# Hybrid transformer block: issuing the first gathers of each routed layer in the stage ahead of it, and routing the second layer inside linear attention

**Trace summary.** The page is one execution under the profiler, slowest core; times in us unless marked ns, Lnnn a source line. Parts: engine busy times, 40 slices in busy tenths (PEclk is TensorE's granted clock), DMA queues, the critical chain, the costliest instruction groups (busy, mean ns, idle before and its releaser), DMA issues. The chain is left out here.

```text
span 1739.8 us, 33733 instructions
## 1 busy us (share of the span) xinstructions
PE 1593.1 (92%) x12444; PEld 1236.1 (71%) x12444; DVE 1181.4 (68%) x2402; ACT 901.0 (52%) x1944; POOL 637.1 (37%) x401
## 2 busy tenths in 40 slices
PE   4999999999999999999999999999869978557899
PEld 3777777777777777777777777777647766455677
DVE  7766667776667777666777766677455785568467
ACT  4666666667666666766666676666431103213110
POOL 2555334445333444533344453333145002043600
PEclk8999999999999999999999999999988999858899
DMA  3000000000000000000000000000501000030201
GB/s 90 6 6 11 6 6 6 6 6 13 16 6 6 12 6 6 20 9 5 6 12 6 6 12 16 6 6 12 133 16 46 1 10 1 2 97 8 53 7 43
DMA packets 49534, 32.22 MB, mean 19 GB/s; under 512 B 11617, under 2 KB 48225, under 8 KB 49121
## 3 DMA queue, kind: packets, MB, share of 16 engines
q1 hardware_dynamic: 47072, 25.37, 5.5%
q0 software_dynamic: 2304, 4.72, 1.1%
HBM read 21.69 MB, written 8.39 MB: 17 GB/s over the span
## 5 line engine op out<-in xcount | busy, mean ns | idle before, releaser
L943 ACT ACTIVATE probs<-S,negmax 128x640 f32<-128x640 f32 (+7 forms) x512 | 380.2, 743 | 358.3 <-DVE negmax L1163 354.9
L1163 DVE TENSOR_REDUCE negmax<-S 128x1 f32<-128x640 f32 (+7 forms) x512 | 386.0, 754 | 234.8 <-PE S L680 214.1
L677 PE MATMUL S<-wide 128*128 128x512 f32 (+3 forms) x1536 | 401.4, 370 | 17.1 <-DVE wide L1048 12.2
L697 PE MATMUL TP<-ident,probs 128*128 128x128 f32 x2304 | 352.5, 280 | 16.5 <-ACT PT L908 12.9
L697 PEld LDWEIGHTS TP<-ident,probs 128*128 128x128 f32 x2304 | 253.1, 140 | 157.6 <-issue 92.7
L1231 POOL TENSOR_TENSOR wide<-KT,wide 64x1024 fp32r<-64x1024 f32 x124 | 302.4, 2439 | 103.4 <-ACT wide L882 89.3
L710 PE MATMUL O<-PT,V 128*64 128x128 f32 x4608 | 307.9, 278 | 0.0
L1094 DVE COPY PT<-TP 128x512 f32<-128x512 f32 (+3 forms) x384 | 201.5, 552 | 126.3 <-PE TP L697 124.2
L677 PEld LDWEIGHTS S<-wide 128*128 128x128 f32 x1536 | 253.3, 192 | 47.5 <-issue 23.8
L710 PEld LDWEIGHTS O<-PT,V 128*64 128x64 f32 x4608 | 246.3, 136 | 20.2 <-issue 5.4
L1224 POOL TENSOR_TENSOR wide<-QT,wide 64x1024 fp32r<-64x1024 f32 x62 | 147.3, 2375 | 303.3 <-ACT wide L882 275.3
(11 more groups left out here) (260 smaller groups left out, 1975.5 us busy)
## 6 DMA issues: line engine op xcount, KB each, us to landing
wqk<-wqk_in SPq DMA_DIRECT2D x34, 128.0 KB, 2.1
table<-xn_f SPq DMA_DIRECT2D x8, 512.0 KB, 3.5
w<-w_in SPq DMA_DIRECT2D x8, 512.0 KB, 8.6
wu<-wu_in SPq DMA_DIRECT2D x33, 64.0 KB, 2.0
X<-x_in SPq DMA_DIRECT2D x4, 512.0 KB, 5.7
table<-weights_f SPq DMA_DIRECT2D x8, 256.0 KB, 2.7
out<-X SPq DMA_DIRECT2D x8, 256.0 KB, 2.3
keylow<-keyrow_in SPq DMA_DIRECT2D x2, 512.0 KB, 5.8
```

The lines of the kernel that those rows point to most:

```text
L677: nc.tensor.matmul(S[h][:, a * P:b * P], Q2[:, u, h, i * P:(i + 1) * P], part[:, u, h, a * P:b * P], start=part is KH, stop=part is KL and ...
L697: last = nc.tensor.transpose(TP[n % 2][:, (k - a) * P:(k - a + 1) * P], probs[:, h, pi % 2, k * P:(k + 1) * P], ident[:, :])
L943: nc.scalar.activation(probs[:, h, i % 2, 0:w], S[h][:, 0:w], ACT.Exp, bias=negmax[:, i % 2, h:h + 1], accum_out=rowsum[:, u, i, h:h + 1]) ...
L1163: nc.vector.tensor_reduce(out=negmax[:, i % 2, h:h + 1], in_=S[h][:, 0:(i + 1) * P], op=ALU.max, axis=AX.X, negate=True).then_inc(max_read ...
```

**Timings so far.**

| quantity | us |
|---|---|
| median of 3 runs | 1740.69 |
| the profiled execution's own time | 1741.59 |
| its span in the trace | 1739.8 |

**Computes.**

```python
x = x + attn_a(layernorm(x), w_q, w_k, w_v, w_u, b_u)   # causal softmax, 16 heads of 64
x = x + ffn(layernorm(x), ...)
x = x + attn_b(layernorm(x), w_qkv, w_proj, b_proj)     # linear attention, 16 heads of 8
x = x + ffn(layernorm(x), ...)

def attn_b(x):          # per head
    q, k = relu(q), relu(k)
    z = 1 / (einsum(ksum, q) + eps)
    return (einsum(einsum(v, k), q) * z) @ w_proj.T + b_proj

def ffn(x):             # 64 experts, 6 per token, CAP = 48 slots per expert
    scores = sigmoid(x @ router_weight.T)
    top_idx = top_k(scores + expert_bias, 6)
    probs = top_scores / sum(top_scores)
    # the first CAP tokens of each expert take its slots, in token order
    y = gelu(xs @ w1) @ w2                  # xs: token rows gathered by slot
    out = zeros.at[token_of].add(y * probs)
    return out + gelu(x @ sw1.T) @ sw2.T    # the shared expert
```

**Change tried.** Five things are changed. The first three gathers of each routed layer are issued by GpSimd at the end of the stage ahead (`pool_gather`), behind the stores of the table. `rows` and `hid` are allocated once; `hid` is zeroed in causal attention, whose QT and KT now lie in it, and not again. In causal attention the slot products stand one shared-expert step earlier on TensorE, and VectorE adds the last two shared-expert tiles. The constants of linear attention and of the second router are loaded during the first `routed`, which also aggregates its layer-norm statistics tile group by tile group. `layernorm`, `router` and `experts` are removed: linear attention routes batch b-1 during its own batch b with the `Route` methods, with four lists of 128 x 512 in place of one of 128 x 2048, and computes the shared expert at its end.

```diff
+        self.idx_ready = sem(f"idx_ready_{tag}")
...
     def dve_pick(self, dve, r):
         found = self.first[:, r * 8:(r + 1) * 8]
         self.link(dve, self.nc.vector.max(found, self.keys[:, :]))
-        self.link(dve, self.nc.vector.match_replace(self.keys[:, :], found, self.keys[:, :], -1.0))
+        if r < CAP // 8 - 1:
+            self.link(dve, self.nc.vector.match_replace(self.keys[:, :], found, self.keys[:, :], -1.0))
...
+    def dve_keep_lists(self, dve, b):
+        at = 2 * b * CAP
+        self.link(dve, self.nc.vector.tensor_copy(self.both[:, at:at + CAP], self.first[0:E, :]))
+        self.link(dve, self.nc.vector.tensor_copy(self.both[:, at + CAP:at + 2 * CAP], self.first[E:, :]))
...
+    def pool_gather(self, pool, rows, table, gather_idx, gathered):
+        pool.wait_ge(self.idx_ready, 1)
+        pool.wait_ge(self.xn_stored, 16 * B)
+        pool.wait_ge(self.w_stored, 16 * B)
+        for n in range(GS):
+            pool.nop(nofuse=True)
+            self.nc.gpsimd.indirect_dma_start(out=rows[:, n, :], out_offset=None, in_=table,
+                                              in_offset=bass.IndirectOffsetOnAxis(ap=gather_idx[:, n:n + 1], axis=0))\
+                .then_inc(gathered[0], 16)
...
+        self.nc.vector.tensor_scalar(gather_idx[:, :], self.slot_tok[:, :], float(T), None, ALU.add).then_inc(self.idx_ready, 1)
...
+        rows = sb("rows", [P, NS, TW])
+        hid = sb("hid", [P, 2, GE // 2, 2 * P])
+        gathered = [[sem(f"gathered{g}_f{n}") for g in range(NE)] for n in range(2)]
...
+        loads = [(wq[:, :], wqB_in), (wkv[:, :], wkvB_in), (wp[:, :], wpB_in), (bp[:, :], bpB_in),
+                 (headmask[:, :], headmask_in), (rw[:, :], rw_in), (eb[:, :], eb_in),
+                 (keyrow[0:E, :], keyrow_in[:, 0:GC]), (keyrow[E:, :], keyrow_in[:, GC:N]), (sw1[:, :], sw1_in),
+                 (sw2[:, :, :], sw2_in.rearrange("(k p) c -> p k c", p=P))]
+        routed(nc, X, ident, w1, w2, keylow, table, *slots, mean_var, rstd, shift, None, "f0", rows, hid, gathered[0], loads)
+        attention_b(nc, X, XT, mean_var, rstd, shift, ident, consts, table, slots, rows, gathered[1])
         if stop == "b":
             return store(nc, X, out, sem)
-        experts(nc, X, XT, mean_var, rstd, shift, ident, rw_in, eb_in, w1_in, w2_in, w1, w2, keylow, sw1_in, sw2_in,
-                keyrow_in, table, slots, out)
+        routed(nc, X, ident, w1, w2, keylow, table, *slots, mean_var, rstd, shift, out, "f1", rows, hid, gathered[1])
...
+                if q + 1 < NG:
+                    shared_first(q + 1)
+                if q == NG - 2:
...
+            dve.wait_ge(s_joined, NG - 2)
+            for q in range(NG - 2, NG):
+                xs = X[:, q * GT:(q + 1) * GT, :]
+                dve.wait_ge(s_copied, q + 1)
+                nc.vector.tensor_tensor(xs, xs, shared_out[:, q % 2, :].rearrange("p (t c) -> p t c", t=GT), ALU.add)\
+                    .then_inc(s_joined, 1)
...
+            nc.gpsimd.memset(hid[:, :, :, :], 0.0).then_inc(hid_zeroed, 1)
...
+            for q in range(NG - 2):
...
+            route.pool_gather(pool, rows, table, gather_idx, gathered)
...
-def experts(nc, X, XT, mean_var, rstd, shift, ident, rw_in, eb_in, w1_in, w2_in, w1, w2, keylow, sw1_in, sw2_in,
-            keyrow_in, table, slots, out):
-    layernorm(nc, X, mean_var, rstd, shift, "f1")
-    router(nc, X, XT, rstd, shift, ident, rw_in, eb_in, sw1_in, sw2_in, keyrow_in, table,
-           w1_in, w2_in, w1, w2, keylow, *slots, False, "f1")
-    routed(nc, X, ident, w1, w2, keylow, table, *slots, mean_var, rstd, shift, out, "f1")
...
+        if out is None:
+            @block.sync
+            def _(sp):
+                consts_loaded = sem("consts_loaded")
+                sp.wait_ge(gathered[0], 16 * GS)
+                for dst, src in loads:
+                    sp.dma_start(dst, src).then_inc(consts_loaded, 16)
+                sp.wait_ge(consts_loaded, 16 * len(loads))
...
-            for n in range(NS):
+            for n in range(GS, NS):
                 pool.nop(nofuse=True)
                 nc.gpsimd.indirect_dma_start(out=rows[:, n, :], out_offset=None, in_=table,
                                              in_offset=bass.IndirectOffsetOnAxis(ap=gather_idx[:, n:n + 1], axis=0))\
                     .then_inc(gathered[n // GS], 16)
-                if n == GS:
-                    nc.gpsimd.memset(hid[:, :, :, :], 0.0).then_inc(hid_zeroed, 1)
...
-            act.wait_ge(hid_zeroed, 1)
...
+                    dve.wait_ge(stat_step, 2 * GT * k + GT)
+                    for t in range(k * GT, (k + 1) * GT):
+                        nc.vector.bn_aggr(mean_var[:, t, :], stats[:, t, :]).then_inc(stat_step, 1)
...
-                dve.wait_ge(stat_step, NT)
-                for t in range(NT):
-                    nc.vector.bn_aggr(mean_var[:, t, :], stats[:, t, :]).then_inc(stat_step, 1)
...
+def attention_b(nc, X, XT, mean_var, rstd, shift, ident, consts, table, slots, rows, gathered):
+    gather_idx, slot_key, _ = slots
+    wq, wkv, wp, bp, headmask, rw, eb, keyrow, sw1, sw2 = consts
...
+            def add_bias(b):
                 pool.wait_ge(normed, (b + 1) * BT)
                 xs = X[:, b * BT:(b + 1) * BT, :]
                 nc.gpsimd.tensor_tensor(xs, xs, bp[:, :].unsqueeze(1).to_broadcast([P, BT, C]), ALU.add)\
                     .then_inc(biased, 1)
 
+            def normalise(b):
+                pool.wait_ge(turned, 2 * (b - 1))
+                for k in range(BT):
+                    t = b * BT + k
+                    nc.gpsimd.tensor_scalar(xn[:, b % 2, k, :], X[:, t, :], rstd[:, t:t + 1], shift[:, t:t + 1],
+                                            ALU.mult, ALU.add).then_inc(normed, 1)
+
+            for u in range(2):
+                nc.gpsimd.memset(vv[:, u, :, C:], 1.0).then_inc(ones_set, 1)
+            route.pool_clear(pool)
+            for b in range(B):
+                add_bias(b)
+                if b == 1:
+                    normalise(2)
+                if b == 2:
+                    route.pool_normalise(pool, 0)
+                    normalise(3)
+            pool.wait_ge(biased, B)
+            for b in range(1, B):
+                route.pool_chosen(pool, b - 1)
+                route.pool_normalise(pool, b)
+                route.pool_weights(pool, b - 1)
+            route.pool_chosen(pool, B - 1)
+            route.pool_weights(pool, B - 1)
+            for q in range(NG - 1):
+                xs = X[:, q * GT:(q + 1) * GT, :]
+                pool.wait_ge(s_copied, q + 1)
+                nc.gpsimd.tensor_tensor(xs, xs, shared_out[:, q % 2, :].rearrange("p (t c) -> p t c", t=GT), ALU.add)\
+                    .then_inc(s_joined, 1)
+            route.pool_gather(pool, rows, table, gather_idx, gathered)
...
+            def turn_x(r):
+                if r:
+                    pe.wait_ge(route.keys_ready, r)
+                pe.wait_ge(y_added, 2 * (r + 1))
+                route.pe_turn_x(pe, r, TURN)
+
+            def turn_mask(r):
+                pe.wait_ge(route.scored, r + 1)
+                route.pe_turn_mask(pe, r, rt[:, :])
...
+            turn_in(0)
+            for n in range(6):
+                project(0, n)
+            pe.wait_ge(ones_set, 2)
+            sum_kv(0)
+            for b in range(B):
+                more = b + 1 < B
+                outputs(b, 0)
+                outputs(b, 1)
+                if more:
+                    turn_in(b + 1)
+                    project(b + 1, 0)
+                    project(b + 1, 1)
+                outputs(b, 2)
+                outputs(b, 3)
+                if b:
+                    turn_x(b - 1)
+                if more:
+                    project(b + 1, 2)
+                    project(b + 1, 3)
+                turn_o(b, 0)
+                if more:
+                    project(b + 1, 4)
+                turn_o(b, 1)
+                if more:
+                    project(b + 1, 5)
+                if b:
+                    route.pe_logits(pe, b - 1, rt[:, :])
+                project_out(b)
+                if more:
+                    sum_kv(b + 1)
...
+            shared_second(1)
+            route.pe_logits(pe, B - 1, rt[:, :])
+            shared_first(3)
+            shared_second(2)
+            turn_mask(B - 1)
+            for q in range(3, NG):
+                if q + 1 < NG:
+                    shared_first(q + 1)
+                if q == NG - 1:
+                    pe.wait_ge(route.xt_copied, 2 * B)
+                    route.pe_slots(pe, yo[:, :])
+                shared_second(q)
...
+            act.wait_ge(ones_set, 2)
+            copy_in(0)
+            for n in range(4):
+                copy_kv(0, n)
+            copy_q(0, 0)
+            copy_q(0, 1)
             for b in range(B):
-                if b + 1 < B:
-                    copy_projections(b + 1)
-                for h in range(2):
+                more = b + 1 < B
```

(169 more changed lines are left out.)

505 lines of the change are left out of this document (94 added, 411 removed).

**Estimate beforehand.** Bound by chains from stage to stage and, in the second router, by VectorE, not by the products. Gains 7 + 2 + 22 + 2 = 33 us, from 1740.69 to 1708 us; range 1688 to 1724.

**Effect.** New time over old: 0.9854, so faster.

The kernel takes 1716.3 us, the median of 4 runs (1715.46 to 1716.83), against 1741.45 us for the kernel before in the same comparison (4 runs, 1739.9 to 1742.7): 0.9854 of it, with a 95% interval from 0.9838 to 0.9870, that is 25 us less. The profiled execution took 1716.29 us, with a span of 1714.4. The mean granted clock of TensorE over the span went from 0.960 to 0.972.

The account below looks back on a forecast made before the run.

Parts of the forecast that it names:

- First layer's start: First routed layer, indices to ScalarE's first copy: 8 us instead of 14.4, with early gathers and no memset; gain 6 to 7.
- Aggregation of the statistics: Behind the first routed layer: 2.2 us of statistics aggregation move under that layer's products; 2 us gained.
- The tail behind linear attention: Linear attention's last addition to second indices: 52 us instead of 94, 42 fewer, leaving VectorE's last share.
- the rounds: VectorE's list work behind linear attention's last addition: fifteen rounds at about 1.5 us each.
- The second layer's start: Second routed layer: starts perhaps 2 us sooner, as its gathers no longer wait for a barrier and memset.
- Linear attention's stage: Four batches carrying statistics, two markings and nine rounds of list work: stage 20 us longer, leaving 22 net of the 42.
- fills VectorE's waits for projections: Linear attention's batches: part of the added work fits into VectorE's waits, within the estimate of 20 us longer.
- The way to a slower kernel that the prediction named: Each batch's marking waits for GpSimd, TensorE and ScalarE; batches grow 15 us or more, time 1748 us; slower: 0.03.

**Why the prediction was right in direction and missed in one term.**

The main cause of the 25 us is the routing of the second layer moved under linear attention: the stretch from the last addition of linear attention to the second layer's indices became 42.4 us shorter (94.0 to 51.6) and linear attention's own stage 27.8 us longer, a gain of 14.6. The early gathers gave 4.9 and 2.5 us from the indices of each layer to its first scatter product, the aggregation of the statistics inside the first layer 1.8, and the first indices come 1.3 us sooner.

Each of the two large parts was undone by a run. With linear attention, layer norm and router put back one behind the other, and the early gathers of the first layer kept, the kernel took 1729.3 us: by the ratios to before, about 14 us are lost, of which 2 belong to the second layer's gathers and 2.5 to the constants, which that run loads in the stage again. With only the gathers put back into the layers it took 1729.2 us, 13 us more than the changed kernel; 11.7 of them can be read off the trace between the indices and the first scatter products. That is more than the 7.4 us that these two starts gained against the kernel before, because in the changed kernel work stands behind the indices that a late gather has to wait for. So the two losses are not shares of the 25 us.

The prediction was 1708 us, a gain of 33; point by point:

- First layer's start, predicted 8 us from indices to first copy in place of 14.4, a gain of 6 to 7. Measured 8.3 us, a gain of 6.1 at the first copy. The first scatter product comes 6.2 us sooner, but 1.3 of these are the earlier indices, which the prediction did not count; behind the indices 4.9 were gained. The reason given was half right: the prediction named barrier, gather issues and memset together. With the gathers late and no memset, the way from first gather to first scatter product was 14.85 us; with the memset 15.36. The memset, which the trace named as the releaser, was worth 0.5 us, because TensorE had turned the rows that it seemed to hold up only 0.5 us before it ended (1303.84 and 1304.34). A new wait took about 1.5 us back: the second group's rows, still issued behind the barrier, held TensorE until 1305.10, while the first group's split products were ready at 1303.63.
- Aggregation of the statistics, predicted 2. From the last addition to the finished shift it was 4.93 us and is 3.09: 1.8.
- The tail behind linear attention, predicted 52 us in place of 94. Measured 51.6, of which VectorE is busy in 41.8. Of the terms only the rounds had a price, 15 at 1.5 us; they took 19.4 us of VectorE's busy time, since the last round of each list has no match_replace. VectorE's wait of 4.1 us for the last scores stands in the stretch too and was not named. So it is in part luck that the total came out this close.
- The second layer's start, predicted 2. From indices to first scatter product 17.2 us became 14.75: 2.5.
- Linear attention's stage, predicted 20 us longer. This is the step that failed: 1431.15 to 1509.94 was 78.8 us, 1423.76 to 1530.40 is 106.6, so 27.8 longer. These 8 us are nearly the whole miss (33 - 8 = 25). They hide a larger one: the prediction gave each of the four batches 5 us, and from the first division to the last addition they grew by 36.5, while the stage's beginning, for which it counted nothing, became 8.6 us shorter. That these offset each other is luck.

Four batches of 1024 tokens, 0 to 3, make up that stage. The failing step said that part of the added work "fills VectorE's waits for projections". In sum it did not: over the whole stage VectorE's busy time grew by 24.4 us, from 40.5 to 64.9, and its idle time did not shrink but went from 38.3 to 41.8. The statistics and markings stand behind the addition; there TensorE now waits for VectorE, because the marking comes ahead of the masking of the sums of k and v that the next outputs need (ready at 1474.45, masked from 1480.86 on). And the waits ahead of the addition grew, because the same change put more on TensorE and ScalarE there: the turning and copying of the routed rows, the logits, and the copies of v, which ScalarE took over. Between the first division and the last addition TensorE's busy time went from 40.7 to 61.4 us, ScalarE's from 12.7 to 33.0; part of that is the second batch's projections, which moved behind the first division. The stage's beginning, 24.5 us to the first division becoming 15.9, is shorter by that shift and because the constants are loaded already.

Three runs show what TensorE's order and clock have in it. With the logits moved behind the output projection, the three batches that have them become 3.6 us shorter together, from their first division to the end of the last addition. With all output products moved ahead of the next batch's projections, the wait inside the divisions of batch 2 falls from 4.7 to 0.4 us, but the wait at the addition rises from 2.2 to 8.7, and the kernel is 0.44% slower (in part at a lower granted clock); so those waits were not the loss in themselves. And with seven idle products filling TensorE's wait for the marking, batch 2 takes 25.8 us in place of 29.0 at a granted clock of 1.00 in place of 0.79. The prediction had no term for the clock. In the kernel before this stretch ran at 1.00 throughout, but its first routed layer shows the same behaviour: behind a wait of 10.6 us three transposes took 0.90 us, and 0.49 later in the layer.

```profile
1302.94 0.90 PE L1716 MATMUL late_f<-ident,rows_f 128*128 128x128 f32 x3 [10.64 <-DMA rows_f<-table,gather_idx]
...
1320.83 0.49 PE L1716 MATMUL late_f<-ident,rows_f 128*128 128x128 f32 x3
```

Marking and chain now alternate, TensorE stands idle for 6.6 us in each of two batches, and comes back at the lower of its two clocks.

The way to a slower kernel that the prediction named, batches that grow by 15 us each on the chain through GpSimd, TensorE and ScalarE, was in the right stage, but not the right wait. In the batches the marking never waited for its scores; only the last one, in the tail behind them, did (4.1 us). What waited was the addition, and TensorE for the marking. The growth from the first division to the last addition was 36.5 us, unevenly: counted from addition to addition, 2.9, 2.8, 11.2 and 19.6 us in batches 0 to 3. No run took the list work alone out of the batches, and none let VectorE mask the sums of k and v ahead of the marking; how the remaining growth splits stays open.

**What to carry to other kernels.**

Work moved under another stage is hidden only if it stands where its engine waits and puts nothing on the engines it waited for: count the added work of every engine on the chain, not only of the one being filled. A transfer issued in the stage ahead takes its wait off the start of the next (6.1 us to the first copy here), but the next transfer then becomes the wait. Here the tail of a stage on one busy engine came out within 1 us of its estimate, and the loop of alternating engines missed by 8.

**What the runs showed of the hardware.**

The same batch, with the same instructions, took 24.3 us at a granted clock of 0.99 and 28.45 at 0.80, in two kernels that differ only in where the gathers are issued, and with 2.86 us of waiting ahead of its first outputs in both. Behind 6.6 us in which TensorE waited for the mask, eight output products took 2.26 us; behind 6.2 us of filling products and 0.6 us of waiting they took 1.22, close to the ratio of the two levels of 1.2 and 2.4 GHz. The Trainium skill (TensorE: Matmul & The Clock Gate, "What's actually happening") says that a gate ahead of the array halves its clock when TensorE has lately been idle; by that rule, the trace agrees, with these two durations.

A 128 x 512 float32 product took 0.87 us at a granted clock of 1.00, as two records of the trace; twelve of them took 10.46 us. Whoever takes a record for a product sizes it at half.
